# A gated cross-attention and six local-attention layers on one core: a new instruction sequence per engine in the first stage, and softmax rows with q normalised ahead of the scores

**Profile.** How to read it: one execution, slowest core, us unless ns; L and a number is a source line. 1 busy time by engine, 2 the same in 40 slices (tenths; PEclk the granted TensorE clock), 3 DMA queues, 4 the chain that set the end, 5 groups by cost and what they waited for, 6 DMA issues and landing times. The chain is left out here.

```text
span 3203.0 us, 61371 instructions
## 1 busy us (share of the span) xinstructions
PE 3024.3 (94%) x22720; PEld 1926.7 (60%) x22720; DVE 1924.8 (60%) x3332; ACT 2015.2 (63%) x5497; POOL 1364.6 (43%) x1442
## 2 busy tenths in 40 slices
PE   5665789999999999999999999999999999999997
PEld 2332566666666666666666666666666666666663
DVE  4665576655666666566655656566566666666652
ACT  3332467667767767766766766766776776776670
POOL 4554354443444444344434444444343444444430
PEclk8776899999999999999999999999999999999998
DMA  6552100002010002010001010011000020100001
GB/s 228 211 188 81 47 2 1 1 3 80 1 41 1 1 3 80 2 41 1 3 10 71 1 41 1 3 41 40 10 32 2 3 80 1 41 1 1 1 2 53
DMA packets 33223, 116.49 MB, mean 36 GB/s; under 512 B 4196, under 2 KB 15648, under 8 KB 24736
## 3 DMA queue, kind: packets, MB, share of 16 engines
q1 hardware_dynamic: 31776, 110.47, 9.8%
q10 hardware_dynamic: 1152, 2.10, 0.2%
HBM read 76.90 MB, written 35.65 MB: 35 GB/s over the span
## 5 line engine op out<-in xcount | busy, mean ns | idle before, releaser
L1036 PE MATMUL pj<-wqkv,xs 128*128 128x512 f32 x3456 | 954.0, 417 | 16.1 <-POOL xs L993 16.1
L997 POOL TENSOR_TENSOR qk<-qk,rot_b 128x512 f32<-128x512 f32 x384 | 492.4, 1282 | 1047.0 <-DVE qk L1235 1040.9
L1036 PEld LDWEIGHTS pj<-wqkv,xs 128*128 128x128 f32 x3456 | 627.1, 190 | 205.3 <-issue 68.3
L1185 ACT ACTIVATE probs<-sc,nb,rn 128x128 f32<-128x128 f32 x1536 | 681.5, 461 | 34.7 <-DVE nb L1250 33.6
L1120 PE MATMUL pj<-xc,ffw 128*128 128x512 f32 x1056 | 498.7, 600 | 3.7 <-DVE xc L1278 3.7
L1152 ACT ACTIVATE sq<-pj 128x512 f32<-128x512 f32 x384 | 230.2, 599 | 372.0 <-PE pj L1036 372.0
L1009 POOL TENSOR_TENSOR probs<-probs,rs 128x512 f32<-128x512 f32 x384 | 398.7, 1044 | 107.4 <-DVE rs L1258 107.4
L1004 POOL TENSOR_TENSOR qk<-qk,rn 128x512 f32<-128x512 f32 x192 | 199.6, 1045 | 417.4 <-ACT rn L1169 417.4
L1232 DVE TENSOR_TENSOR rot_b<-pj,table 128x512 f32<-128x512 f32 x384 | 260.8, 679 | 168.9 <-ACT sq L1152 167.5
L1247 DVE TENSOR_REDUCE mx<-sc 128x8 f32<-128x1024 f32 x192 | 234.7, 1222 | 196.8 <-PE sc L1070 194.9
L1100 PE MATMUL pj<-oT,ffw 128*128 128x512 f32 x768 | 337.5, 592 | 0.8 <-DVE oT L1263 0.8
(11 more groups left out here) (157 smaller groups left out, 4274.8 us busy)
## 6 DMA issues: line engine op xcount, KB each, us to landing
parts<-wqkv SPq DMA_DIRECT2D x30, 1024.0 KB, 4.9
wqkv<-parts SPq DMA_DIRECT2D x30, 1024.0 KB, 5.6
ffw<-in_Wqkv SPq DMA_DIRECT2D x36, 512.0 KB, 5.8
ffw<-in_W SPq DMA_DIRECT2D x12, 704.0 KB
ffw<-in_Wo SPq DMA_DIRECT2D x6, 1024.0 KB
ffw<-in_W SPq DMA_DIRECT2D x6, 640.0 KB
kept<-x ACTq DMA_DIRECT2D x8, 256.0 KB, 4.0
oT<-kept SPq DMA_DIRECT2D x2, 1024.0 KB, 6.0
```

The lines of the kernel that those rows point to most:

```text
L997: pool.tensor_tensor(v.qk[:, c, :], v.qk[:, c, :], v.rot_b[:, c % 2, :], ALU.add).then_inc(sum_ready.sem, 1)
L1036: mm = pe.matmul(pj[slot][:], v.xs[:, t % 2, xp, k, :], v.wqkv[:, c, wp, k, :], start=(n == 0 and k == 0), stop=(n == 2 and k == KC - 1))
L1185: x = act.activation(v.probs[:, c % 2, n * P:(n + 1) * P], sc[:, e, pair * P:(pair + 1) * P], ACT.Exp, bias=v.nb[:, m, e, pair:pair + 1], ...
```

**Starting point.**

| what | before |
|---|---|
| median of 3 runs | 3206.92 us (3206.13 to 3207.96) |
| profiled execution, its own time | 3204.82 us |
| its span | 3203.0 us |
| PE busy | 3024.3 us, 94% |
| DVE busy | 1924.8 us, 60% |
| ACT busy | 2015.2 us, 63% |
| POOL busy | 1364.6 us, 43% |

**Computes.**

```python
def _L0_xattn_ref(query, key, value, ...):          # first stage: x (4, 512, 256), ctx (4, 64, 256), 16 heads of 16
    scores = qk / math.sqrt(dk)
    mean_sim = scores.mean(axis=(-2, -1))
    max_sim = scores.max(axis=-1).mean(axis=-1)
    probs = jax.nn.softmax(scores, axis=-1)
    entropy_proxy = jnp.var(probs, axis=-1, ddof=1).mean(axis=-1)
    feats = jnp.stack([mean_sim, max_sim, entropy_proxy], axis=-1)
    ...                                              # small network: a temperature t per batch row and head
    attn_scores = qk / (2.0 * t)
    attn = jax.nn.softmax(attn_scores, axis=-1)
    ...
def attn_layer(x, Wqkv, qs, ksc, Wo):                # stack: 6 layers, 16 heads of 64, window 64
    ...
    q = l2norm(q) * qs
    k = l2norm(k) * ksc
    ...                                              # rotary, with a scale
    out = local_attention(q, k, v)                   # softmax over 128 keys, masked
    return out.reshape(b, n, INNER) @ Wo
for i in range(DEPTH):
    x = attn_layer(shift_tokens(x), ...) + x
    x = ffn_layer(shift_tokens(x), ...) + x          # layer norm, 256 to 2 x 682, gelu gate, back to 256
```

**Patch.** In the first stage each engine gets a written sequence of its own, over rows j+1 to j-3, with the waits that this order needs; GpSimd's splits are spread by a table; the attended values of one row and its output use one bank of PSUM, half after half, beside the two banks of the transposes; the means of the scores come from sums of q (accumulated by ScalarE) and of k, instead of small matmuls over the scores' operands. In the stack GpSimd multiplies q as well as k by its factor before the transposes; VectorE takes the maximum and subtracts it, ScalarE runs one exponential over 128x1024, VectorE sums it, and ScalarE in place of VectorE copies the transposed probabilities; ORDER is another list. The core of the diff:

```diff
-        v.nb = sb("nb", [P, 2, 2, 4])
-        v.probs = sb("probs", [P, 2, 512])
-        v.psums = sb("psums", [P, 2, H])
-        v.rs = sb("rs", [P, 4, 4])
+        v.probs = sb("probs", [P, 2, 1024])
+        v.psums = sb("psums", [P, 2, 8])
+        v.rs = sb("rs", [P, 2, 8])
...
+    SPLITS = (6, 0, 3, 2, 0, 0, 3, 4, 1, 0, 0, 5, 0, 0, 2, 1, 9)
...
+            for n, more in enumerate(SPLITS):
+                for u in range(done, done + more):
                     split(u)
-                done += head
-                pool.wait_ge(t_ready.sem, t_ready.at(b, 1))
-                for t in range(TILES):
-                    by_temperature(b, t)
-                    more = 2 if t % 2 == 0 else 1
-                    if b == B - 1:
-                        more = 1 if t == 0 else 0
-                    for u in range(done, done + more):
-                        split(u)
-                    done += more
-            for u in range(done, len(order)):
-                split(u)
+                done += more
+                if n < B * TILES:
+                    by_temperature(n // TILES, n % TILES)
...
-            def score_means(b):
-                pe.wait_ge(q_ready.sem, q_ready.at(b, 2))
-                pe.wait_ge(ksum_ready.sem, ksum_ready.at(b, 1 + KC))
-                for t in range(TILES):
-                    for m in range(KC):
-                        o = 256 + (KC * t + m) * 8
-                        mm = pe.matmul(pj[2][:, o:o + 8], v.xqT[:, m, t * P:(t + 1) * P], v.ksbd[:, m, :], start=True, stop=True)
-                mm.then_inc(m_full.sem, 1)
...
+                for m in range(KC):
+                    pe.matmul(av[:, m * 8:m * 8 + 8], v.mean_w[:], ksbd[b % 2][:, m, :], start=True, stop=True)
...
+            for j in range(-1, B + 3):
+                on(j, scores, 0)
+                on(j + 1, mean)
+                on(j - 3, output, 0)
+                on(j + 1, keys)
+                on(j - 2, turned, 1)
+                on(j - 1, features)
+                on(j - 3, output, 1)
+                on(j - 1, hidden)
+                on(j - 1, temperature)
+                on(j, scores, 1)
+                on(j - 2, turned, 2)
+                on(j, values)
+                on(j + 1, variance)
+                on(j - 3, next_mean)
+                on(j - 2, turned, 3)
+                on(j, scores, 2)
+                on(j - 3, next_variance)
+                on(j - 2, attended, 0)
+                on(j - 1, turned, 0)
+                on(j, scores, 3)
+                on(j + 1, queries)
+                on(j - 2, attended, 1)
...
+                                   accum_out=qsum[:, m:m + 1]).then_inc(q_ready.sem, 1)
...
+                    dve.tensor_scalar(ksbd[b % 2][:, m, :], v.bmask, v.ksum[:, m:m + 1], qsum[:, m:m + 1], ALU.mult, ALU.mult).then_inc(m_ready.sem, 1)
...
 ORDER = """
-P10 D-12 T01 P11 T02 T03 A-10 D-13 A-11 O-10 T10 N10 S00 V-12
-P12 V-13 E00 D00 P13 D01 E01 A-12 T11 P14 N11 E02 E03 P15
-V00 O-11 A-13 S01 T12 V01 D02 D03 W00 A00 A01 S10 T13 V02
-P20 P21 E10 D10 V03 D11 E11 W01 N20 O00 S11 T20 E12 V10
-A02 M00 A03 V11 P22 D12 O01 E13 D13 P23 T21 O10 R00 P24
-A10 A11 P25 N21 V12 S20 T22 G00 V13 A12 U00 E20 P30 D20
-P31 T23 E21 G01 D21 A13 U01 T30 G02 N30 S21 P32 V20 E22
-U02 P33 V21 O11 E23 P34 P35 D22 N31 T31 G03 T32 U03 G04
-S30 P40 E30 D23 V22 U04 P41 D30 O20 A20 P42 A21 T33 E31
-V23 D31 P43 G05 A22 V30 P44 N40 N41 T40 H05 A23 S31 O21
-V31 P45 Y00 E32 E33 Y01
+V-11 P10 P11 V-12 O-10 E00 N10 V-13 D00 A-10 A-11 P12 O-11 P13
+S01 A-12 A-13 T10 P14 T11 N11 V00 W00 E01 S10 V01 P15 P20
+D01 E10 T12 P21 N20 D10 A00 A01 P22 W01 O00 V02 P23 V03
+T13 N21 P24 A02 O01 A03 M00 S11 V10 V11 P25 R00 A10 A11
+O10 P30 T20 P31 T21 D11 E11 G00 T22 T23 U00 G01 N30 S20
+P32 D20 V12 E20 V13 U01 P33 P34 T30 O11 A12 A13 P35 S21
+G02 T31 P40 P41 E21 U02 N31 D21 V20 G03 U03 S30 P42 V21
+G04 T32 P43 D30 T33 A20 A21 E30 O20 U04 V22 G05 H05 V23
+N40 N41 S31 A22 O21 A23 V30 E31 P44 Y00 T40 T41 P45 T42
+D31 S40 T43 Y01
...
-        return {"T": (qk_ready, c + 1), "V": (pT_ready, c + 1), "S": (p_ready, 2 * c + 2),
+        return {"T": (qk_ready, c + 1), "V": (pT_ready, c + 1), "S": (dm_ready, c + 1),
...
                 if kind == "N":
                     tau = unit(i, step)
-                    pool.wait_ge(rn_ready.sem, rn_ready.at(tau, 2 * c + 1))
-                    pool.wait_ge(sum_ready.sem, sum_ready.at(tau, 2 * c + 2))
-                    k3 = v.qk[:, 2 * c + 1, :].rearrange("p (h d) -> p h d", h=8)
-                    r3 = v.rn[:, t % 2, 16 * c + 8:16 * c + 16].unsqueeze(2)
-                    pool.tensor_tensor(k3, k3, bcast(r3, (P, 8, DH)), ALU.mult).then_inc(kn_ready.sem, 1)
+                    for j in range(2):
+                        pool.wait_ge(rn_ready.sem, rn_ready.at(tau, 2 * c + 1 + j))
+                        pool.wait_ge(sum_ready.sem, sum_ready.at(tau, 2 * c + 1 + j))
+                        x3 = v.qk[:, 2 * c + j, :].rearrange("p (h d) -> p h d", h=8)
+                        r3 = v.rn[:, t % 2, 16 * c + 8 * j:16 * c + 8 * j + 8].unsqueeze(2)
+                        pool.tensor_tensor(x3, x3, bcast(r3, (P, 8, DH)), ALU.mult).then_inc(qn_ready.sem, 1)
                 if kind == "D":
                     tau = unit(i, step)
                     pool.wait_ge(rs_ready.sem, rs_ready.at(tau, c + 1))
-                    p3 = v.probs[:, c % 2, :].rearrange("p (n j) -> p n j", n=4)
-                    pool.tensor_tensor(p3, p3, bcast(v.rs[:, c, :].unsqueeze(2), (P, 4, P)), ALU.mult).then_inc(pn_ready.sem, 1)
...
+                    for j in range(2):
+                        p3 = v.probs[:, c, j * 512:(j + 1) * 512].rearrange("p (n j) -> p n j", n=4)
+                        pool.tensor_tensor(p3, p3, bcast(v.rs[:, c, 4 * j:4 * j + 4].unsqueeze(2), (P, 4, P)), ALU.mult).then_inc(pn_ready.sem, 1)
...
                     tables(EXP_AND_LN)
-                    m = c // 2
-                    act.wait_ge(nb_ready.sem, nb_ready.at(u, m + 1))
-                    act.wait_ge(pT_full.sem, pT_full.at(u, c - 1))
-                    for n in range(4):
-                        h, pair, e = head(c, n), 2 * (c % 2) + n // 2, n % 2
-                        col = 16 * (h // 8) + h % 8
-                        x = act.activation(v.probs[:, c % 2, n * P:(n + 1) * P], sc[:, e, pair * P:(pair + 1) * P], ACT.Exp,
-                                           bias=v.nb[:, m, e, pair:pair + 1], scale=v.rn[:, t % 2, col:col + 1],
-                                           accum_out=v.psums[:, t % 2, h:h + 1])
-                    x.then_inc(p_ready.sem, 1)
+                    act.wait_ge(dm_ready.sem, dm_ready.at(u, c + 1))
+                    act.activation(v.probs[:, c, :], v.probs[:, c, :], ACT.Exp).then_inc(p_ready.sem, 1)
+                if kind == "V":
+                    act.wait_ge(pT_full.sem, pT_full.at(u, c + 1))
+                    act.wait_ge(av_full.sem, av_full.at(u, c - 1))
+                    act.activation(v.pT[:, c % 2, :], tr[slot][:], ACT.Copy).then_inc(pT_ready.sem, 1)
...
                 if kind == "S":
                     dve.wait_ge(s_full.sem, s_full.at(u, c + 1))
-                    dve.wait_ge(rn_ready.sem, rn_ready.at(u, 2 * c + 2))
                     dve.tensor_reduce(v.mx[:], sc[:].rearrange("p e (n j) -> p e n j", n=4), AX.X, ALU.max).then_inc(mx_ready.sem, 1)
                     dve.wait_ge(mx_ready.sem, mx_ready.at(u, c + 1))
-                    own = v.rn[:, t % 2, 16 * c:16 * c + 8].rearrange("p (n e) -> p e n", e=2)
-                    dve.scalar_tensor_tensor(v.nb[:, c, :, :], v.mx[:], -1.0, own, ALU.mult, ALU.mult).then_inc(nb_ready.sem, 1)
-                if kind == "V":
-                    dve.wait_ge(pT_full.sem, pT_full.at(u, c + 1))
-                    dve.wait_ge(av_full.sem, av_full.at(u, c - 1))
-                    dve.tensor_copy(v.pT[:, c % 2, :], tr[slot][:]).then_inc(pT_ready.sem, 1)
+                    dve.wait_ge(pT_full.sem, pT_full.at(u - 1, 2 * c + 2))
+                    dve.tensor_tensor(v.probs[:, c, :].rearrange("p (n e j) -> p e n j", n=4, e=2), sc[:].rearrange("p e (n j) -> p e n j", n=4),
+                                      bcast(v.mx[:].unsqueeze(3), (P, 2, 4, P)), ALU.subtract).then_inc(dm_ready.sem, 1)
                 if kind == "D":
                     dve.wait_ge(p_ready.sem, p_ready.at(u, c + 1))
-                    dve.wait_ge(pn_ready.sem, pn_ready.at(u - 1, c + 1))
-                    dve.reciprocal(v.rs[:, c, :], v.psums[:, t % 2, 4 * c:4 * c + 4]).then_inc(rs_ready.sem, 1)
+                    dve.wait_ge(pn_ready.sem, pn_ready.at(u - 1, 2 * c + 2))
+                    dve.tensor_reduce(v.psums[:, c, :], v.probs[:, c, :].rearrange("p (n j) -> p n j", n=8), AX.X, ALU.add).then_inc(ps_ready.sem, 1)
+                    dve.wait_ge(ps_ready.sem, ps_ready.at(u, c + 1))
+                    dve.reciprocal(v.rs[:, c, :], v.psums[:, c, :]).then_inc(rs_ready.sem, 1)
```

(170 more changed lines are left out.)

197 lines of the change are left out of this document (57 added, 140 removed).

**After the run.** Faster: a run takes 3.3% less time than it did.

| what | before | after |
|---|---|---|
| median of 4 runs | 3206.64 us | 3100.70 us (3094.02 to 3104.01) |
| ratio, 95% interval | | 0.9666 (0.965 to 0.9683) |
| profiled span | 3203.0 us | 3092.2 us |
| PE busy | 3024.3 us | 2972.7 us |
| DVE busy | 1924.8 us | 2083.8 us |

The kernel is 106 us faster; 40 us were forecast. First, where the stage ends and the stack begins: the line of the stack's first projection, before and then after, with the start of its first and its last instruction at the end.

A forecast was written before the change was run, and what follows sets the result against it. TensorE was taken to bound the stack (0 gain) and waits from written sequences the first stage (36 us for rows, perhaps 4 us more): 40 us off 3207 us gives 3167 us, range 3135 to 3200 us.

The forecast's parts named there:

- a row of the stage, put at 55 us: First stage: sequences interleaved over more batch rows bring a row from 67 us to an estimated 55 us.
- the stack, put at 0: Stack: TensorE sets the time and its matmuls are unchanged, so 0 gain, within about 10 us either way.
- the stage is bound by waits that the written sequences cause: First stage: no engine busy over 60 of 100 us; VectorE waits 39 us for scores late in TensorE's sequence.
- 36 us for three rows: First stage: three row periods, each 12 us shorter, make 36 us less.
- 4 us for the ends: First stage: the pipeline's ends and the removed small matmuls give perhaps 4 us more.
- some 40 us of VectorE's work in a period: First stage: VectorE's work is about 40 us in a row's period of 67 us, GpSimd's the same.
- its own matmuls in a pass are the same: Stack: TensorE, busy all 800 us between 1200 and 2000 us, runs unchanged matmuls in a pass.
- ScalarE's relief: Stack: ScalarE loses 681.5 + 318.3 us, gets 192 larger exponentials and 384 copies; counted 0, as TensorE sets the time.
- the way in which the prediction saw the kernel become slower: Stack: fixed order makes TensorE wait about 3 us in each of 24 passes, 72 us, giving about 3240 us; slower: 0.13.

**Why the prediction was wrong, and where it was right.**

**The main cause.** The first stage is 72.5 us shorter because its engines' sequences no longer make VectorE wait, and the stack is 32.4 us shorter, some 25 us of it because TensorE's steps stand in a better order, which the new softmax rows make possible. Two terms of the prediction failed: a row of the stage, put at 55 us, took 44.3 us, and the stack, put at 0, gave 32.4 us. With the old sequences put back on the engines, and the stage's new operations kept, the kernel took 3173.19 us, against 3100.70 us with the new ones; with the old stack behind the new stage it took 3133.06 us.

**The stage: mechanism right, size wrong.** The prediction said that the stage is bound by waits that the written sequences cause, and put a row of it at 55 us instead of 67, with 36 us for three rows and 4 us for the ends. A row took 44.3 us, so three rows gave 3 x (67.1 - 44.3) = 68 us; the first row's temperature came 9 us earlier (71.0 to 61.8 us). The prediction had the bound in hand, some 40 us of VectorE's work in a period, and then added 15 us "for latencies" that no row supported. Measured, VectorE is busy for 97.63 of 100 us in the middle of the stage, so the period is its work: 0.976 x 44.3 = 43 us. In that stretch VectorE is idle for 2.4 us of 100: work of other rows fills the latencies. With the old sequences the very same 255 instructions of VectorE left it idle for 146 of 344 us, now for 55 of 263 us.

**What of the sequence it is stays open.** GpSimd's spread of the splits is not it: put back alone, the time was 3101.07 us. TensorE's, VectorE's and ScalarE's sequences were not put back one at a time. TensorE's mean granted clock over the stage was 0.74 with the old sequences and 0.85 with the new, a mean between its two levels, 1.2 and 2.4 GHz; the engine was busy for 204 of 344 us there and 185 of 263 us here. What part of the gain came through the clock was not separated.

**The stack: the step that failed is from "its own matmuls in a pass are the same" to "I count 0 for the stack".** They are the same, and TensorE was the bound, as forecast. But what a step of them takes depends on what stands beside it. A busy share of 100% hid this, because the ends of matmuls are modelled; the starts show it. A pass took 116.89 us and takes 115.53 us with the same matmuls and without waits in most passes. With the old softmax rows under the new order, 67 of TensorE's 77 groups of steps in a pass took the same time as in the kernel after, to 0.02 us, and ten groups beside its waits held the whole difference: the order sets the pass, not the rows. The clearest term is the values' step: 16 small matmuls alone take 0.615 us, 32 in a row 1.082 us, so each pair joined saves 0.148 us. The old order had 13 groups of them, the new one has 8, which is 9.40 - 8.66 = 0.74 us of the 1.36 us; most of the rest is what the neighbours of small tiles pay. Four transposes of q or k take 0.437 us ahead of a step with whole tiles and 0.529 us ahead of the values; the old order goes from whole to small tiles (values or scores) 18 times in a pass, the new one 14 times, some 0.6 us by an estimate from such rows. Taking seven joined pairs apart again made a pass 2.42 us and the kernel 56.5 us longer: in each pass seven times 0.147 us are the values' own, 0.47 us stand where a new wait for VectorE came in, and the rest is with the neighbours.

The Trainium skill, in "TensorEngine Tiling (Array Packing)", section "Key Properties", says that changing the tiling mode drains TensorE. The rows agree with it: the values use 128x64 tiles and their neighbours others, and each group of them costs 0.148 us extra, while four transposes of the probabilities behind four of q or k, all with the same tiles, cost no more in the kernel after than eight of one kind (0.438 + 0.437 us against 0.873 us). No run here shows the drain itself.

**ScalarE's relief: right that it is worth nothing by itself.** Its exponentials and sums fell by 798 us, and the kernel did not follow. With the new rows in the old order TensorE waited for GpSimd's product of q and k, and the kernel took 3842.72 us. With the old rows in the new order TensorE waited for VectorE's copies of the probabilities, a pass took 119.78 us, and the kernel 3215.93 us. So the better order needed the new rows to run without waits; which of their parts it needed was not tested one by one, but ScalarE in place of VectorE copying the probabilities is the one that the waits name. That also judges the way in which the prediction saw the kernel become slower, an order fixed in advance that makes TensorE wait for q's product: the danger was real, at 31 us a pass for the wrong order, but the order that came with the rows shows no wait in most passes.

**What is left of the 33 us.** Some 25 us are the passes; 4.8 us ahead of the first feed-forward part and 3.9 us at the end were seen in the traces and not tested.

**What to carry to other kernels.**

Where no engine is busy for more than 60% in a stage of several independent rows, take the busiest engine's work in a period as the first estimate of the period that interleaved sequences can reach (here 43 of 44.3 us), and added latency needs a row that shows a chain which cannot overlap. Where an engine is shown busy at 100%, compare starts from pass to pass and group by group, not busy time: the same instructions in another order may take another time. An order and the operations whose latencies it was made for are one change; either half alone can cost more than both gain.

**What the runs showed of the hardware.**

An operation of VectorE with two inputs in SBUF waited for one of GpSimd. The same scaling of 128x1024 took 1.23 us with GpSimd idle and 2.88 us where two products of GpSimd followed each other beside it; from the timeline of VectorE and then of GpSimd, in the kernel after:

```profile
156.68 2.88 DVE L699 SCALAR_TENSOR_TENSOR v_odd<-v_odd,ffw 128x1024 f32<-128x1024 f32 x1
...
179.59 1.23 DVE L699 SCALAR_TENSOR_TENSOR v_odd<-v_odd,ffw 128x1024 f32<-128x1024 f32 x1
```

```profile
154.71 3.76 POOL L289 TENSOR_TENSOR oT<-oT,ffw 128x1024 f32<-128x1024 f32 x2 [1.23 <-ACT ffw L546]
158.43 2.88 POOL L289 TENSOR_TENSOR table<-table,ffw 128x1024 f32<-128x1024 f32 x1
```

The product that began during VectorE's operation took 2.88 us too, instead of some 1.9 us. This fits what the Trainium skill says in "SBUF — State Buffer", section "SBUF: two separate sides": VectorE with two SBUF inputs and GpSimd share a pair of ports under an exclusive lock, held for a whole instruction. The 16 scalings of the stage took 1.37 us in the mean before and 1.86 us after, so the denser stage pays some 8 us of VectorE's time for it (16 x 0.49 us), and VectorE's 97.63 busy us of 100 hold such waits too. The group before, and then after:

```profile
L673 DVE SCALAR_TENSOR_TENSOR v_odd<-v_odd,ffw 128x1024 f32<-128x1024 f32 x16 | 21.9, 1370 | 0.5
```

```profile
L699 DVE SCALAR_TENSOR_TENSOR v_odd<-v_odd,ffw 128x1024 f32<-128x1024 f32 x16 | 29.8, 1864 | 0.6
```
